# A decoder layer with routed experts: the last three position operations move to the end of VectorE's step, and GpSimd's scatters of a tile move one step later

## What was changed

The operations that read the ranks from PSUM stay where they are. The product with the one-hot table, its sum, and the copy to integers become a stage `place` of their own, which stands last in the last woven group of the same step. GpSimd scatters tile i-6 where it scattered tile i-5; in the last two steps it scatters tile i-5 at the end of the step, so step 35 scatters two tiles.

```diff
             def emit(t, i):
-                a_, c, d, e = t.later(-1), t.later(-3), t.later(-4), t.later(-5)
+                a_, c, d, f = t.later(-1), t.later(-3), t.later(-4), t.later(-6)
                 if live(i, 0):
                     self_products(t)
-                if live(i, 5):
-                    scatter(e)
+                if live(i, 6) and i < LAST - 1:
+                    scatter(f)
...
                         .then_inc(S["routed"], 1)
+                if i >= LAST - 2:
+                    scatter(t.later(-5))
...
                     .then_inc(S["rank_read"], 1)
                 yield
+
+            def place(t):
+
+                n, step, at = t.n + 1, S["pos_step"], t.n * 3
                 dve.wait_ge(step, at + 1)
                 wide = [P, TOPK, EXPERTS]
                 v.tensor_tensor(row_at, onehot[:, t.slot], row_of[:].unsqueeze(1).broadcast_to(wide), ALU.mult)\
...
-                those((cross_softmax, b, 2), (router, d, 4), (self_out_then_gate, a_, 1), (cross_out, c, 3))
+                those((cross_softmax, b, 2), (router, d, 4), (self_out_then_gate, a_, 1), (cross_out, c, 3),
+                      (place, e, 5))
```

## The computation

```python
x = _layernorm(x + _L0_attn_ref(x, ...))
x = _layernorm(x + _L0_xattn_ref(x, ctx_2048, ...))
# mixture of experts, per token
scores = softmax(xt @ Wg.T)
group_scores = scores.reshape(T, G, E // G).max(axis=-1)      # G = 4 groups of 4 experts
gidx = top_k(group_scores, 2)[1]
topi = top_k(masked, 4)[1]                                    # among the experts of those 2 groups
h = silu(einsum('td,eid->eti', xt, W1)) * einsum('td,eid->eti', xt, W3)
y = einsum('etd,te->td', einsum('eti,edi->etd', h, W2), combine)
x = _layernorm(x + y + z)                                     # z: the shared experts
```

## Where the time went without the edit

| what | value |
|---|---|
| time, median of 3 runs | 1075.69 us (1074.82 to 1075.89) |
| the profiled execution | 1072.81 us, span 1071.0 us |
| busy: TensorE, VectorE, ScalarE, GpSimd | 916.0, 766.1, 535.8, 667.5 us |
| VectorE busy between 300 and 400 us | 90.86 us of 100 |
| TensorE busy between 300 and 400 us | 93.88 us of 100 |
| the position copy `pos`, three steps | 302.9 to 337.4 us, so 17.25 us a step |
| TensorE waits for the self attention's output, 200 to 600 us | 18.9 us in 23 steps |
| VectorE waits for the projection of the cross attention, 200 to 600 us | 8.1 us in 23 steps |
| last scatter of the loop, first load of sorted rows | issued at 634.83 us, landed about 650.6 us |

### One profiled run, no edit

One profiled execution on the slowest core, in us unless ns is written; L12 is line 12 of the kernel. 1 busy time (PEld: TensorE's weight loads), 2 busy tenths in 40 slices (PEclk: granted clock), 3 DMA queues, 4 the chain that ended last, 5 costly groups with the idle time before them and its releaser, 6 DMA issues.

```text
span 1071.0 us, 25321 instructions
## 1 busy us (share of the span) xinstructions
PE 916.0 (86%) x6584; PEld 699.2 (65%) x6585; DVE 766.1 (72%) x2777; ACT 535.8 (50%) x1336; POOL 667.5 (62%) x794
## 2 busy tenths in 40 slices
PE   3689849999999999999998677999999999999900
PEld 1367737777777777777776465777777777777700
DVE  5578939898998999898998653565565656565544
ACT  0357637777777777777777222222222222222214
POOL 3755727687777777687774432656666665656643
PEclk9799969999999999999998578999999999999965
DMA  3042742222212121222221134666656666666576
GB/s 114 26 169 77 224 124 78 81 66 71 72 66 91 56 82 57 81 67 71 72 91 56 42 108 116 107 106 104 109 102 108 105 105 106 104 105 105 95 224 262
DMA packets 88199, 107.17 MB, mean 100 GB/s; under 512 B 10615, under 2 KB 78938, under 8 KB 87771
## 3 DMA queue, kind: packets, MB, share of 16 engines
q1 hardware_dynamic: 59939, 65.61, 20.7%
q0 software_dynamic: 26880, 36.32, 18.5%
q10 hardware_dynamic: 1296, 4.19, 1.0%
HBM read 52.57 MB, written 53.51 MB: 99 GB/s over the span
## 4 chain that ended last, share of the span: by engine, by line
PE 47%; DVE 31%; issue 6%; DMA 6%; ACT 4%; POOL 3%; SPq 2%; DVEq 0%; ACTq 0%; POOLq 0%
PE ps_a L761 11%; PE ps_qkv L750 8%; PE ps_score L750 8%; DVE ps_qkv L1215 7%; PE ps_a L691 4%; PE ps_kv L720 3%; PE ps_c L590 3%; PE ps_c L728 3%; DMA sum_rows<-base 2%; DMA out_rows<-k_blk 2%; POOL rstd L1025 2%; PE ps_a L584 1%; DVE resid L1311 1%; DVE o_round L1210 1%; DVE ps_qkv L1235 1%
## 5 line engine op out<-in xcount | busy, mean ns | idle before, releaser
L1090 POOL DMA_INDIRECT sum_rows<-prod,sum_row x144 | 223.5, 1552 | 163.8 <-DVE sum_row L1521 120.5
L1036 POOL TENSOR_TENSOR prod<-qk 128x256 f32<-128x256 f32 (+3 forms) x128 | 192.8, 1538 | 15.1 <-ACT qk L793 15.1
L1044 POOL DMA_INDIRECT sorted_rows<-x,pos x128 | 126.8, 990 | 50.9 <-issue 35.0
L761 PE MATMUL ps_a<-w,c_prob_t 88*128 x576 | 148.2, 379 | 0.7 <-DVE c_prob_t L1513 0.7
L761 PEld LDWEIGHTS ps_a<-w,c_prob_t 88*128 88x128 f32 x576 | 108.9, 189 | 39.4 <-issue 10.0
L793 ACT ACTIVATE k_blk<-ps_kv 128x256 f32<-128x256 f32 x144 | 55.3, 384 | 117.7 <-PE ps_kv L720 117.7
L1215 DVE TENSOR_REDUCE ps_qkv<-prod 128x16 f32<-128x256 f32 (+3 forms) x128 | 98.7, 817 | 11.4 <-POOL prod L1036 11.4
L750 PE MATMUL ps_qkv<-w,k_blk 128*128 x288 | 98.2, 464 | 0.0
L750 PE MATMUL ps_score<-w,k_blk 128*128 x288 | 98.0, 463 | 0.0
L819 ACT ACTIVATE k_blk<-ps_kv,k_bias_blk,k_scale_blk 128x128 f32<-128x128 f32 x256 | 95.6, 456 | 0.1
L1530 DVE TENSOR_SCALAR prod<-ps_a,hit_gate 128x256 f32<-128x256 f32 x144 | 69.7, 484 | 32.7 <-PE ps_a L761 31.4
(11 more groups left out here) (244 smaller groups left out, 2226.7 us busy)
## 6 DMA issues: line engine op xcount, KB each, us to landing
k_blk<-sorted_rows SPq DMA_DIRECT2D x144, 133.0 KB, 2.1
w<-in_w SPq DMA_DIRECT2D x3, 2816.0 KB
w<-sum_rows SPq DMA_DIRECT2D x14, 512.0 KB, 6.2
xt_in<-in_x_t SPq DMA_DIRECT2D x32, 128.0 KB, 2.5
ctx_in<-in_ctx_t SPq DMA_DIRECT2D x32, 128.0 KB
x_in<-in_x SPq DMA_DIRECT2D x32, 128.0 KB, 2.2
sum_rows<-x SPq DMA_DIRECT2D x32, 128.0 KB, 2.6
sum_rows<-base SPq DMA_DIRECT2D x28, 128.0 KB, 2.5
```

The costliest lines, as they stand in the source:

```text
L761: last = mm(ps_a[:, 0:DIM], hidden_t[0:HALF, (c - 1) % 2, j], w2[:, j, bass.ds(e_before * DIM, DIM)], start=(j == 0), stop=(j == 1))
L1036: last = g.tensor_tensor(products(t, r), q[:, 4 * r:4 * r + 4].unsqueeze(2).broadcast_to(shape), k[:, 0:m].unsqueeze(1).broadcast_to(shape ...
L1044: g.indirect_dma_start(out=sorted_dram, out_offset=bass.IndirectOffsetOnAxis(ap=pos[:, t.ring, j:j + 1], axis=0), in_=x2[:, t.ring], in_of ...
L1090: g.indirect_dma_start(out=sum_dram[c % SUMS], out_offset=bass.IndirectOffsetOnAxis(ap=sum_row[:, k:k + 1], axis=0), in_=down[:, k], in_of ...
```

## Forecast, written ahead of the run

VectorE and TensorE were taken to hold each other up in 17.24 us steps; VectorE's 0.68 - 0.23 = 0.45 us gain, capped by TensorE at about 0.4, over 24 to 26 steps gives about 10 us: 1066.0 us, range 1061 to 1072.5.

## Measured

The kernel now needs 0.7% less time.

The changed kernel takes 1068.84 us (1066.41 to 1069.82, 5 runs), the kernel before 1075.89 us (1074.82 to 1077.45, 5 runs). The ratio is 0.993, with an interval of 0.9912 to 0.9948. The profiled execution took 1068.35 us, against 1072.81 us before.

What follows compares the result with a forecast made beforehand.

Steps and rivals of the forecast that it cites:

- The operations are cheap in the last group: In the last group, ahead of the next layer norm's variance, two operations cost about 0.15 and 0.08 us among independent work.
- the prediction had 0.68: In front of the self attention, moving the three position operations away frees about 0.68 us a step.
- TensorE caps the gain: At VectorE's reciprocal, which needs TensorE's mix products: it can move up only 0.4 us before a new wait appears.
- VectorE's idle time of 1.1 us a step: In full steps of 17.24 us, VectorE was said to sit idle about 1.1 us, TensorE about 1.05 us.
- The first lands ahead of the residual that sits 0.31 us idle for TensorE, and costs nothing: In the last group, the first moved operation was to fill VectorE's 0.31 us wait at a residual, at no cost.
- The number of steps: Between steps before 170 us, partly held by loads, and the last five: 24 to 26 full steps gain, about 10 us.
- the less than 1 us that was allowed for them: In the last steps, two operations ahead of the second residual's variance cost some 0.2 us each, less than 1 us.
- The scatters at the end stay hidden: At the end, three tiles of scatters, some 15 us, stay behind the sync queue's table of tails, ending at 647 us.
- The feared push of 5 us: End scatters delay the first expert load about 5 us; part of a case giving about 1080 us; chance of slower 0.04.

## Afterwards

### Why the prediction was right, and where its gain was 3 us too large

The prediction was 1066.0 us, 0.4 us a step over 24 to 26 steps; measured are 1068.84 us, 0.3 us a step.

**Main cause, shown.** Three position operations that depend on one another (a product, its sum, a copy to integers) stood on VectorE in front of the self attention, on the chain of waits that sets the length of the step. From the router's row maximum to the large score reduction passed 0.80 us in the step that the prediction was read from and 0.68 us in nearly all others; after the change 0.08 us pass. The gain comes from moving them to a group where other stages fill their gaps. With only GpSimd's scatters moved the full step stayed at 17.22 us and the time was 1074.37 against 1076.65 us; with both moves the step is 16.91 us and the time 1068.84 against 1075.89 us. Of the 0.60 us freed in front, about 0.3 us reach the step, whose length TensorE now sets.

**The operations are cheap in the last group: right.** They were to cost 0.23 us where they count, the sum 0.15 and the copy 0.08. From their starts to those of the next operations pass 0.13 us for the sum and 0.06 us for the copy. With the first one, which adds 0.09 us to the 0.11 us that passed between its neighbours, it is 0.28 us, where in front it was 0.72 us in the step that was read and 0.60 us in nearly all others; the prediction had 0.68. In these traces the sum needs 0.27 us to the next start when that one waits for it, and 0.13 us when the next is independent. The count of operations did not change, so the gain is one of order alone. The Trainium skill ("VectorE: DVE Perf Modes", Rules for kernel authors) advises for chained VectorE operations to lower their count and not the semaphores, as the pipeline drains in any case. That way to gain was not tried here.

**TensorE caps the gain: right, and shown; its size came out partly by luck.** TensorE's mix products (cross attention) end shortly before the VectorE reciprocal that reads them, so the reciprocal could move up only some 0.4 us before it had to wait; that was the cap. In the step that was read the distance from their start to its start shrank from 1.08 to 0.71 us, by 0.37 us. But in 21 of 24 steps it was 0.94 to 0.96 us, and shrank by 0.24 us only. There another 0.13 us came from a rounding operation just ahead of the self attention's output, which took 0.43 to 0.47 us before and takes 0.34 us now. The prediction did not have that, and why it became shorter is open. From the mix products to the output it is 0.37 us less all the same. The cap itself is shown: when the last group of scores, 1.22 us of VectorE work a step, was left out as well, VectorE waited 1.41 us at that reciprocal, the distance was still 0.71 us, and the time 1068.43 us. VectorE's own sum, 0.60 - 0.28 = 0.32 us in the common step, would give the measured gain too, so only that experiment tells the two apart. ScalarE has an equal part in the new path, which the prediction did not name: in 14 of 24 steps the chain of waits goes from the mix products through ScalarE, which may overwrite their operand only when they are through, and computes the self attention's exponentials behind that copy. VectorE's idle time of 1.1 us a step, as the prediction had it, is that of its three waits; by its busy time of 90.86 us in 100 it is 1.6 us.

**"The first lands ahead of the residual that sits 0.31 us idle for TensorE, and costs nothing": the step that failed.** That idle time lies ahead of the second residual, that of the cross attention. The first operation also stands ahead of the first residual, that of the self attention, for which VectorE did not wait. It started 2.93 instead of 2.86 us after the self attention's output. TensorE's products of the shared experts go into the bank that this residual reads and start 0.15 us after its end, so they moved by 0.06 us as well, and with them the mix products of the next step. With the three operations two rounds later the first residual was back at 2.86 us and the step at 16.85 us. The sum closes: 0.37 - 0.06 = 0.31 us, measured 0.29 to 0.33 us in most steps. Over 24 steps these 0.06 us are some 1.4 us of the 3 us by which the gain was put too high.

**The number of steps: at the low end.** 24 steps, from tile 7 to tile 31, brought 7.03 us (413.09 to 406.06 us). Ahead of tile 7 nothing was gained (169.62 us before, 169.91 us after): from one of these tiles to the next pass 32.5 us before and 33.7 us after. From tile 31's output to the preparation of the first load of sorted rows pass 65.17 us before and 65.43 us after, so the last steps lose 0.26 us, within the less than 1 us that was allowed for them. One step, tile 21 to 22, took 17.40 us in the profiled execution of the changed kernel, which its neighbours do not show.

**The scatters at the end stay hidden: right.** Three tiles were scattered close together, the last DMA issued at 629.73 us. The sync queue was still writing the zeros behind the experts' rows until about 641 us, and the first load of sorted rows was prepared from 641.4 us on (647.9 us before). The feared push of 5 us did not come.

**GpSimd's move does not shorten the step by itself, but the change can't do without it.** With the positions moved and the scatters left in their old slot the kernel took 1265.5 us in its one run: GpSimd stood in front of the inverse deviation with four scatters that waited for their positions, and VectorE waited 6.24 us a step.

**Open.** In the profiled executions only 4.4 of the 6.5 us gained at the first load of sorted rows are left at the end of the span; from there on the kernels took 423.1 us before and 425.2 us after with the same order of work, and the other kernels lie in between (423.7 us with only the scatters moved). What makes this stretch vary is not known. Whether the move of the scatters brings some of the 2.3 us between the medians above is not known either.

### What to carry to other kernels

Three short operations that depend on one another cost their full latency where nothing is left to weave in between (here 0.60 us), and half of it or less among independent work (0.28 us): put them where other stages still run, and move their reader on the next engine one step on if it would otherwise stand in front of something urgent. Before counting the gain, measure how far the operation that reads the other engine's value can move up before it has to wait (here 0.24 us in most steps, 0.37 us in the one that was read): beyond it little is gained, whatever was freed in front. Measure it in several steps, as the one that is looked at first need not be the common one, and follow every engine that reads the same value. Check every operation behind the new place for another engine that waits for it, also those with no idle time of their own, since 0.07 us there came back in full.

### What was not expected of the hardware

With the scatters left in front of the inverse deviation, a wait cost more than itself. After 4.83 us of idle time TensorE's granted clock was 0.50 for 3.9 us, and the down products of the shared experts took 2.77 us instead of 1.46 us; a wait that was 5.60 us longer (6.24 against 0.64 us) went with a step that was 6.98 us longer (23.89 against 16.91 us). That the clock accounts for the difference was not tested by itself.

And leaving out 1.22 us of work a step from VectorE, which is 90% busy, changed the time by nothing that can be measured (1068.43 against 1068.84 us): its busy share did not say that it set the pace.
